# GpSimd's order of decay terms, selectors and clearing, and the placing of early and late scores, in a decoder layer on eight cores

**Profile.** The page is one execution under the profiler, slowest core; times in us unless marked ns, Lnnn a source line. Parts: engine busy times, 40 slices in busy tenths (PEclk is TensorE's granted clock), DMA queues, the critical chain, the costliest instruction groups (busy, mean ns, idle before and its releaser), DMA issues.

```text
span 93.0 us, 2661 instructions; the slowest of 8 cores (92.8 to 93.0 us)
## 1 busy us (share of the span) xinstructions
PE 81.9 (88%) x1069; PEld 49.6 (53%) x1070; DVE 66.7 (72%) x185; ACT 52.1 (56%) x115; POOL 24.0 (26%) x56
## 2 busy tenths in 40 slices
PE   5959892999999999789898999999899899988990
PEld 1315550474454787532345666766566586755470
DVE  5544499969956853789999999999999202257841
ACT  4025166630061623853488899999789968212850
POOL 6348999991000002000342511011010100003000
PEclk9999999999999999999999999999999999999999
DMA  1899913179997894000000000000000000000000
GB/s 31 158 270 277 236 28 149 47 205 204 280 279 229 193 263 179 0 0 0 4 0 0 11 7 0 7 0 0 7 0 0 7 0 0 7 0 0 4 0 28
DMA packets 3308, 7.22 MB, mean 78 GB/s; under 512 B 480, under 2 KB 1504, under 8 KB 3296
## 3 DMA queue, kind: packets, MB, share of 16 engines
q1 hardware_dynamic: 2720, 5.82, 22.4%
q10 hardware_dynamic: 576, 1.24, 6.0%
HBM read 5.76 MB, written 1.30 MB: 76 GB/s over the span
## 4 chain that ended last, share of the span: by engine, by line
PE 51%; DVE 25%; POOL 11%; issue 4%; ACT 3%; DMA 3%; DVEq 0%; POOLq 0%
PE p_y L880 12%; DVE set_max L1322 12%; PE p_sc L828 9%; POOL Kx L462 5%; PE p_mx L808 4%; PE p_mx L594 4%; DMA xin<-in_x 3%; PE p_mx L891 2%; PE p_mx L602 2%; POOL rstd L456 1%; ACT probs L1120 1%; PE p_sc L979 1%; ACT k_part L1017 1%; PE p_mx L880 1%; POOL q_head L467 1%
## 5 line engine op out<-in xcount | busy, mean ns | idle before, releaser
L1322 DVE TENSOR_REDUCE set_max<-p_mx 128x2 f32<-128x802 f32 x32 | 30.2, 986 | 0.9 <-PE p_mx L808 0.5
L1120 ACT ACTIVATE probs<-p_sc 128x512 f32<-128x512 f32 x48 | 27.0, 594 | 3.9 <-PE p_sc L828 3.1
L828 PE MATMUL p_sc<-Qm,Kx 64*128 64x128 bf16 (+1 forms) x208 | 14.4, 219 | 0.5 <-ACT probs L1120 0.4
L880 PE MATMUL p_y<-probs,Vx 128*32 128x128 f32 (+1 forms) x392 | 14.3, 270 | 0.0
L808 PE MATMUL p_mx<-Kx,Qx 64*128 64x401 bf16 x64 | 11.7, 334 | 1.7 <-DVE set_max L1322 1.0
L828 PEld LDWEIGHTS p_sc<-Qm,Kx 64*128 64x128 bf16 (+1 forms) x208 | 8.8, 95 | 6.7 <-ACT probs L1120 2.7
L880 PEld LDWEIGHTS p_y<-probs,Vx 128*32 128x32 f32 (+1 forms) x392 | 9.4, 109 | 2.5 <-ACT probs L1120 0.9
L508 POOL CAST q_terms<-xmax 128x2 bf16<-128x2 f32 x8 | 1.5, 194 | 29.6 <-DVE xmax L1328 29.6
L1017 ACT ACTIVATE k_part<-p_mx,col 128x1024 bf16<-128x1024 f32 (+1 forms) x6 | 5.4, 928 | 4.0 <-PE p_mx L554 2.4
L1238 DVE CUSTOM_DVE_ANT_0 raw<-p_mx,penalty 128x256 f32<-128x256 f32 x16 | 5.7, 419 | 0.8 <-PE p_mx L594 0.8
L534 PE MATMUL p_sc<-warm 128*128 128x512 bf16 x16 | 4.6, 382 | 1.8 <-POOL decay L477 1.8
(11 more groups left out here) (256 smaller groups left out, 154.4 us busy)
## 6 DMA issues: line engine op xcount, KB each, us to landing
scr_k<-k_part SPq DMA_DIRECT2D x3, 400.2 KB, 3.0
Kx<-scr_k ACTq DMA_DIRECT2D x3, 400.2 KB, 8.3
Kx<-scr_k SPq DMA_DIRECT2D x3, 400.2 KB, 9.3
w<-in_w_all SPq DMA_DIRECT2D x1, 960.0 KB, 8.1
ctx_sb<-in_ctxT SPq DMA_DIRECT2D x1, 512.0 KB, 6.6
mask<-in_masks SPq DMA_DIRECT2D x1, 358.0 KB, 4.6
rowb<-in_row_bias SPq DMA_DIRECT2D x1, 324.0 KB, 7.3
ctx_sb<-in_ctxT SPq DMA_DIRECT2D x1, 288.5 KB, 7.0
```

Of the source, the lines that this page charges most:

```text
L828: return pe.matmul(sc_bank(unit(n, s))[0:keys, c0:c0 + OWN], Kx[rows, p, c * P:c * P + keys], Qm[rows, p, :], start=True, stop=True)
L880: mm = pe.matmul(y_bank[part][tile0:tile0 + VCOLS, y0 + q0:y0 + q0 + width], Vx[0:rows, v0:v0 + VCOLS], probs[0:rows, (2 * n + s) % PROBS, ...
L1120: nc.scalar.activation(probs[0:rows, e + s, 0:width], sc_bank(unit(n, s))[0:rows, 0:width], ACT.Exp).then_inc(bank_done, 1)
L1322: nc.vector.tensor_reduce(set_max[:, p % 2, :, u:u + 1], p_mx[:, 2 - 2 * (idx % 2):4 - 2 * (idx % 2), 0:PIECE], AX.X, ALU.max).then_inc(se ...
```

**Timings so far.**

| what | value |
|---|---|
| time, median of 3 runs | 94.98 us (94.84 to 95.03) |
| the profiled execution: its time, its span | 94.76 us, 93.0 us |
| span of the 8 cores | 92.8 to 93.0 us |
| TensorE (PE) busy | 81.9 us, 88% |
| VectorE (DVE) busy | 66.7 us, 72% |
| ScalarE (ACT) busy | 52.1 us, 56% |
| GpSimd (POOL) busy | 24.0 us, 26% |
| mean granted TensorE clock, by core | 0.998 to 1.000 |
| share of the chain that ended last | PE 51%, DVE 25%, POOL 11% |

**Computes.**

```python
x  : (4, 256, 128)   ctx : (4, 1601, 128)   16 heads of 8
# self-attention on layernorm(x)
att = where(causal, q @ k.T / sqrt(8), -inf)
S   = relu(att[:, 0]); S[..., 0] = 0; S *= 1 - eye       # head 0 gives the decay
FF  = cumsum(shift_down(S), axis=1)
att = att - FF                                           # for all heads
keep = rank(FF among causal keys) < min(50, i + 2) | eye # the pruned keys
y   = softmax(where(keep, att, -inf)) @ v
x   = x + y @ w_proj.T + b_proj
# cross-attention
x   = x + softmax(q2 @ k2.T / sqrt(8)) @ v2 @ Wo.T + bo  # k2, v2 from ctx
# experts
x   = x + routed(top 2 of 8) + shared(2)
```

**Patch.** GpSimd cleared pairs 2 to 7 of `Kx`, then spread the selectors, then made `q_head` and decay's terms. Now VectorE clears pairs 2 and 3, GpSimd clears three pairs, makes `q_head` and decay's terms, and then the selectors and the last pair; of `Vx` only the columns of ones and the last chunk are set. On TensorE the second group of early and late scores is issued between the two raw scores of the last two heads of each row group, in the row groups those don't use; the third decay terms and two of the added drops stand elsewhere.

```diff
-            nc.gpsimd.memset(Kx[:, CLEARED_EARLY:NP].bitcast(F32), MINUS_ONES).then_inc(kx_cleared, 1)
+            p0 = CLEARED_EARLY + CLEARED_BETWEEN     # 2 + 2
+            nc.gpsimd.memset(Kx[:, p0:p0 + CLEARED_FIRST].bitcast(F32), MINUS_ONES).then_inc(kx_cleared, 1)   # 3 pairs
             pool.wait_ge(masks_in, 16)
-            nc.gpsimd.tensor_copy(sel[:], ...).then_inc(sel_ready, 1)
             pool.wait_ge(q_kept, 1)
             nc.gpsimd.tensor_tensor(q_head[:], ...).then_inc(heads_ready, 1)
             pool.wait_ge(nff_ready, 1)
             ...
             nc.gpsimd.tensor_tensor(decay[:, 2], ...).then_inc(decay_ready, 1)
+            nc.gpsimd.tensor_copy(sel[:], ...).then_inc(sel_ready, 1)
+            nc.gpsimd.memset(Kx[:, p0 + CLEARED_FIRST:NP].bitcast(F32), MINUS_ONES).then_inc(kx_cleared, 1)
             nc.gpsimd.memset(Vs[:], 1.0).then_inc(const_step, 1)
-            nc.gpsimd.memset(Vx[:], 1.0).then_inc(const_step, 1)
+            nc.gpsimd.memset(Vx[:, D:(NC - 1) * VROW:VH], 1.0).then_inc(const_step, 1)
+            nc.gpsimd.memset(Vx[:, (NC - 1) * VROW:], 1.0).then_inc(const_step, 1)
...
-            def raw_scores(half, groups):
-                if half:
-                    pe.wait_ge(smin_ready, 2 * (groups[-1] + 1))
-                for s in range(2):
-                    for g in groups:
-                        ...
-                mm.then_inc(raw_made, 1)
+            def raw_head(half, s, groups):
+                for g in groups:
+                    rows = slice(g * GROUP, (g + 1) * GROUP)
+                    mm = pe.matmul(raw_bank[g][:, s * T:(s + 1) * T], q_head[rows, 2 * half + s, :], k_sb[rows, :],
+                                   start=True, stop=True)
+                return mm
+            def raw_scores(groups):
+                raw_head(0, 0, groups)
+                raw_head(0, 1, groups).then_inc(raw_made, 1)
+            def raw_beside(groups, early, late):
+                pe.wait_ge(smin_ready, 2 * (groups[-1] + 1))
+                raw_head(1, 0, groups)
+                early_scores(0, (early,), False)
+                late_scores((late,), False).then_inc(tiles_made, 1)
+                raw_head(1, 1, groups).then_inc(raw_made, 1)
...
             late_scores((1, 3), False).then_inc(tiles_made, 1)
-            pe.wait_ge(tiles_made, 1)
-            early_scores(0, (1, 3), False)
-            late_scores((0, 2), False).then_inc(tiles_made, 1)
             less_decay(neg_bank[0][0], 0, False, (2,))
-            raw_scores(1, (0, 1))
             less_decay(neg_bank[0][1], 0, False, (2,))
             less_decay(late_bank[:, 0], 1, False, (2,))
-            raw_scores(1, (2, 3))
+            pe.wait_ge(tiles_made, 1)
+            raw_beside((0, 1), 3, 2)
+            pe.wait_ge(drop0_ready, 1)
+            add_drop(neg_bank[0][0], 0)
+            add_drop(neg_bank[0][1], 0)
+            pe.wait_ge(tiles_made, 2)
+            raw_beside((2, 3), 1, 0)
...
-            pe.wait_ge(drop0_ready, 1)
-            add_drop(neg_bank[0][0], 0)
+            add_drop(late_bank[:, 0], 1)
             pe.wait_ge(smin_ready, 10)
             turn_minima(0)
-            add_drop(neg_bank[0][1], 0)
-            add_drop(late_bank[:, 0], 1)
             add_drop(late_bank[:, 1], 1)
...
+            def clear_keys(p):
+                nc.vector.memset(Kx[:, p].bitcast(F32), MINUS_ONES).then_inc(kx_cleared, 1)
+            clear_keys(CLEARED_EARLY)                          # after q0_sb, before the scores of head 0
             ...                                                # S0, both tiles
+            clear_keys(CLEARED_EARLY + CLEARED_BETWEEN - 1)    # before nff
             dve.wait_ge(ff_made, 1)
```

More of the change, by code:

```diff
@@ L55 @@
 CLEARED_EARLY = 2
+CLEARED_BETWEEN = 2
+CLEARED_FIRST = 3
 def head_of(pair, s):
@@ L425, in _ @@
                 sp.dma_start(scr_k[part, :, 0:S], k_part[:, part, :]).then_inc(k_written[part], 16)
-            sp.wait_ge(kx_cleared, 2)
+            sp.wait_ge(kx_cleared, 5)
             for part, slot in K_SLOTS[0]:
@@ L461, in _ @@
             pool.wait_ge(ln_done, ALL_TILES)
-            nc.gpsimd.memset(Kx[:, CLEARED_EARLY:NP].bitcast(F32), MINUS_ONES).then_inc(kx_cleared, 1)
+            p0 = CLEARED_EARLY + CLEARED_BETWEEN
+            nc.gpsimd.memset(Kx[:, p0:p0 + CLEARED_FIRST].bitcast(F32), MINUS_ONES).then_inc(kx_cleared, 1)
             pool.wait_ge(masks_in, 16)
-            nc.gpsimd.tensor_copy(sel[:], sel_mask.unsqueeze(2).to_broadcast([H, H // 2, P])).then_inc(sel_ready, 1)
             pool.wait_ge(q_kept, 1)
@@ L477, in _ @@
             nc.gpsimd.tensor_tensor(decay[:, 2], decay_left[:], decay[:, 1], ALU.subtract).then_inc(decay_ready, 1)
+            nc.gpsimd.tensor_copy(sel[:], sel_mask.unsqueeze(2).to_broadcast([H, H // 2, P])).then_inc(sel_ready, 1)
+            nc.gpsimd.memset(Kx[:, p0 + CLEARED_FIRST:NP].bitcast(F32), MINUS_ONES).then_inc(kx_cleared, 1)
             nc.gpsimd.memset(Vs[:], 1.0).then_inc(const_step, 1)
-            nc.gpsimd.memset(Vx[:], 1.0).then_inc(const_step, 1)
-            pool.wait_ge(const_step, 4)
+            nc.gpsimd.memset(Vx[:, D:(NC - 1) * VROW:VH], 1.0).then_inc(const_step, 1)
+            nc.gpsimd.memset(Vx[:, (NC - 1) * VROW:], 1.0).then_inc(const_step, 1)
+            pool.wait_ge(const_step, 5)
             pool.wait_ge(rows_in, 16)
@@ L585, in minus_part @@
                 mm.then_inc(k_minus, 1)
-            def raw_scores(half, groups):
-                if half:
-                    pe.wait_ge(smin_ready, 2 * (groups[-1] + 1))
-                for s in range(2):
-                    for g in groups:
-                        rows = slice(g * GROUP, (g + 1) * GROUP)
-                        mm = pe.matmul(raw_bank[g][:, s * T:(s + 1) * T], q_head[rows, 2 * half + s, :], k_sb[rows, :],
-                                       start=True, stop=True)
-                mm.then_inc(raw_made, 1)
+            def raw_head(half, s, groups):
[13 more added lines that the diff above has]
+                raw_head(1, 1, groups).then_inc(raw_made, 1)
             def cross_values(n, chunks=slice(None)):
@@ L662, in _ @@
             pe.wait_ge(k_split, len(KHALVES) * 2 + 1)
-            raw_scores(0, (0, 1))
+            raw_scores((0, 1))
             pe.wait_ge(k_split, len(KHALVES) * 3)
-            raw_scores(0, (2, 3))
+            raw_scores((2, 3))
             early_scores(0, (0, 2), False)
             late_scores((1, 3), False).then_inc(tiles_made, 1)
-            pe.wait_ge(tiles_made, 1)
-            early_scores(0, (1, 3), False)
-            late_scores((0, 2), False).then_inc(tiles_made, 1)
             less_decay(neg_bank[0][0], 0, False, (2,))
-            raw_scores(1, (0, 1))
             less_decay(neg_bank[0][1], 0, False, (2,))
             less_decay(late_bank[:, 0], 1, False, (2,))
-            raw_scores(1, (2, 3))
+            pe.wait_ge(tiles_made, 1)
[5 more added lines that the diff above has]
+            raw_beside((2, 3), 1, 0)
             def turn_minima(half):
@@ L719, in turn_sums @@
                 return pe.transpose(o, ysT[:, quad, :], ident[:])
-            pe.wait_ge(drop0_ready, 1)
-            add_drop(neg_bank[0][0], 0)
+            add_drop(late_bank[:, 0], 1)
             pe.wait_ge(smin_ready, 10)
             turn_minima(0)
-            add_drop(neg_bank[0][1], 0)
-            add_drop(late_bank[:, 0], 1)
             add_drop(late_bank[:, 1], 1)
-            pe.wait_ge(tiles_made, 2)
+            pe.wait_ge(tiles_made, 3)
             ready_scores(0)
@@ L735, in _ @@
             turn_minima(1)
-            pe.wait_ge(tiles_made, 3)
+            pe.wait_ge(tiles_made, 4)
             early_scores(1, (1, 3), False).then_inc(tiles_made, 1)
@@ L739, in _ @@
                 add_drop(bank, 0)
-            pe.wait_ge(tiles_made, 4)
+            pe.wait_ge(tiles_made, 5)
             pe.wait_ge(sexp_ready, 3)
@@ L1035, in _ @@
                     split_keys(part, half)
-            act.wait_ge(kx_cleared, 2)
+            act.wait_ge(kx_cleared, 5)
             for part, slot in K_SLOTS[1]:
@@ L1065, in _ @@
             nc.scalar.activation(bv_wide[:], p_w[:, 0:P], ACT.Copy).then_inc(bv_ready, 1)
-            act.wait_ge(const_step, 4)
+            act.wait_ge(const_step, 5)
             act.wait_ge(ycT_made["s"], 1)
```

**Estimate beforehand.** TensorE, fed by GpSimd, was taken to set the pace; the second turn of the minima, at 28.30, was to come near 26.85. 94.98 - 1.45 gave 93.5 us, with 93.0 to 94.3 in 8 of 10 cases.

**Effect.** Faster: a run takes 1.4% less time than it did.

| | before | after |
|---|---|---|
| time, median | 94.96 us (94.84 to 95.03) | 93.67 us (93.44 to 93.77) |
| ratio | | 0.9855, 95% interval 0.9814 to 0.9896 |
| the profiled execution: its time, its span | 94.76 us, 93.0 us | 93.57 us, 91.8 us |
| GpSimd busy | 24.0 us | 21.4 us |
| VectorE busy | 66.7 us | 67.7 us |

Executions over 1.5% above the fastest of their kernel (one of four here, 96.18 us, with one core at a lower granted clock) count in medians and not in ranges and ratios; without it the median after is 93.57 us.

What follows compares the result with a forecast made beforehand.

Steps and rivals of the forecast that it cites:

- GpSimd's order: Ahead of raw scores: three cleared pairs instead of six end decay's terms near 13.5 instead of 16.0; TensorE's 1.82 us idle disappear.
- VectorE's clears: Early in VectorE's program: two clears cost about 0.71 us each and fit into idle times of 1.14 and 1.07 us.
- feared triple length: VectorE's clears beside GpSimd's take about 2.1 us each, push nff back by 2.1 us; about 95.6 us; slower 0.05.
- VectorE's minima start 0.75 us earlier: At the top-50 search: VectorE no longer waits 0.77 us for raw scores; its minima start 0.75 us earlier, staying its own bound.
- the last block of raw scores: On TensorE: it starts near 22.65 instead of 23.77, one drop before the first turn; second turn near 26.85 instead of 28.30.
- Nothing behind it takes it back: Behind the second turn: the 1.45 us gained stay, since the values, the projections and the maxima all follow from it.
- Raw scores are there before the penalty: Ahead of VectorE's minima: ScalarE's splits of the keys end about 1.4 us earlier, so raw scores are there before the penalty.

**Why the prediction was right in the total, and which steps missed.**

The prediction was 93.5 us, 1.45 us less than before; the median was 93.67 us, and the ratio makes it 1.4 us less (its interval: 1.0 to 1.8 us less). Its main step was shown, but it missed two terms, 0.34 us more gained up to the second turn of the minima and 0.37 us lost at the experts. They nearly cancel, and that the total fits so closely is luck.

**The main cause, as forecast: GpSimd's order.** GpSimd cleared for 4.26 us before it made decay's terms, and TensorE stood idle for 1.82 us until 16.00 us. With 2.18 us of clearing the last term was done at 13.57 us, before TensorE asked for it, and the idle time was gone. With GpSimd's and VectorE's part of the change alone the second turn of the minima came 1.51 us earlier, counted from the start of nff, the input of VectorE's search; with the whole change 1.79 us; with TensorE's part alone 0.53 us. So GpSimd's order, with VectorE's two clears and the smaller clearing of Vx that belong to it, makes up some 85% of what is won up to there; in this share are the some 0.5 us of the shorter drop and penalty below. The scores in row tiles with the moved drops add 0.28 us to it, half of what they bring by themselves.

**VectorE's clears, as forecast.** They were put at 0.71 us each in idle times of 1.14 and 1.07 us. They took 0.75 us and left 0.27 and 0.20 us; nff started 7.29 us after the first statistics, as before. The feared triple length, which would have made the kernel slower, didn't come.

**"VectorE's minima start 0.75 us earlier": mis-sized.** The forecast took VectorE's wait for TensorE's raw scores (0.77 us) as all that could be won and left VectorE's own chain as it was. From nff the first minimum came 1.28 us earlier (9.70 us before, 8.42 after). The missing 0.5 us are drop and penalty, VectorE's last two instructions ahead of the minima, 0.84 and 0.56 us before and 0.42 each after. Before, they ran beside GpSimd's additions of two tensors; the change has GpSimd done with these earlier. Wherever such an addition was running when drop or penalty began, VectorE's instruction was longer by the rest of the addition less 0.14 us (0.56 gave 0.42, 0.41 gave 0.26, 0.28 gave 0.14, 0.18 gave 0.03). With the additions put back beside them, penalty was at 0.56 us again, drop at 0.47, and the last addition of the kernel came 0.18 us later. The whole 0.42 us of drop were not brought back by an experiment, but they went without one: with TensorE's part alone and GpSimd and VectorE as before, nff came 1.8 us later on one core (granted TensorE clock 0.964), so that drop began after both additions, and it took 0.42 us and not 0.84.

Behind the first minimum the forecast was nearly right: from the start of the last block of raw scores to the second turn it had 0.33 us to win, and 0.25 us were won; the block itself started 1.53 us earlier and not 1.12, as VectorE's minima were earlier.

On drop and penalty, the Trainium skill, "SBUF — State Buffer", section "Who interferes with whom", says that a VectorE instruction with two inputs in SBUF contends with a GpSimd instruction that reads SBUF, one with at most one such input does not, and that the shared port pair is an exclusive lock. The traces agree for drop and penalty against additions, and for nff, which has one input in PSUM and kept its 0.42 us beside GpSimd's q_head. They don't agree for GpSimd's scaling of bq_row, which reads SBUF too: with another 0.37 us of it to run, penalty kept its 0.42 us, and the scaling took 0.71 us and not 0.54.

**"Nothing behind it takes it back": this step failed.** The gain of 1.79 us reached the experts, and there VectorE stood still for 0.41 us instead of 0.04 ahead of the logits, with all its waits met, on all cores. The two clears had moved VectorE's program by two instructions. With one instruction less the logits started on time and MAX8 behind them started 0.14 us late; with two more (each clear in two halves) the whole 0.37 us were saved. Counted in the instructions that the trace lists, the place is the same in these kernels (number 187, counted from zero), and in the last one it lies ahead of a wait that is not yet met. So what costs is a place that VectorE reaches after a fixed number of instructions, and whether it is seen depends on what the engine would do there. In the kernel before, the instruction at this place was not late; there the logits and MAX8 (0.47 us) may have covered it, which no run shows. A transfer of instructions, 8 KB on DMA queue 14, also moves with VectorE's number of instructions: it started 1.06 to 1.34 us after the logits before, 0.65 to 0.94 us after them with the change, and 1.16 to 1.19 us ahead of them with two instructions more. A boundary in the loading of VectorE's program would fit both, but it is not shown as the cause: with the change the transfer starts only when the standstill is over, and with two instructions more it starts 1.0 us before instruction 187. Why the place lies there stays open. The Trainium skill, "Runtime: NRT & Kernel Launch", section "Instruction fetch mechanics", says that each engine's instructions are refilled in blocks of 256 and that the cost of crossing a boundary is mostly hidden. A boundary would fit the moving transfer; the 0.37 us, if they are its cost, were not hidden here.

**"Raw scores are there before the penalty": true on cores whose context comes in time, and only there.** TensorE makes the cross keys from the context ahead of its wait for decay, and that wait had covered up late context. Before, on core 3, a late context cost TensorE 0.38 us and shortened the wait for decay to 1.20 us, and the rest of the kernel came no later:

```profile
10.82 1.96 PE L554 MATMUL p_mx<-ctx_sb,w 128*128 128x512 f32 x4 [0.38 <-issue]
...
15.89 0.39 PE L534 MATMUL p_sc<-warm 128*128 128x512 bf16 x1 [1.20 <-POOL decay L477]
```

After, on core 0, 0.32 us of the same wait go on to the first minimum, and from there to the end (TensorE, then VectorE):

```profile
10.74 1.95 PE L559 MATMUL p_mx<-ctx_sb,w 128*128 128x512 f32 x4 [0.32 <-issue]
```
```profile
19.20 0.42 DVE L1257 CUSTOM_DVE_ANT_0 raw<-p_mx,penalty 128x256 f32<-128x256 f32 x1 [0.34 <-PE p_mx L596]
```

The last addition comes 86.27 us after the first statistics on core 0, and 85.95 on core 3. With GpSimd's part alone, on a chip where one core's context came so late that TensorE waited 1.01 us, that core's last addition came 87.46 us after them, and 86.22 to 86.23 on the two cores with context in time.

**What to carry to other kernels.**

When an engine off the chain holds up the one on it, sort its list by who waits for what, and count the gain only up to the next bound; then look at the bound itself, since instructions of the engine you moved may have been hindering it. Taking out a wait also takes out the slack that hid late transfers: look at the slowest core's inputs before and after. If a gain shrinks far behind the change, on an engine whose waits are all met, compare that engine's idle time instruction by instruction, and try the change with an instruction more or less.

**What the runs showed of the hardware that was not expected.**

- VectorE's two-input instructions from SBUF (drop, penalty; 0.424 us alone) last longer by the remaining time of a GpSimd addition already running, less 0.14 us: 0.03 to 0.42 us in the cases above. Beside GpSimd's one-input scaling of bq_row, which ran for another 0.37 us, penalty kept its 0.42 us; the scaling took 0.71 us there, and 0.54 to 0.55 where neither drop nor penalty ran.
- VectorE's program has a place, ahead of instruction 187 of those the trace lists (counted from zero), where it stands still for 0.37 us. It cost 0.37 us with the whole change, 0.14 with one instruction less and nothing with two more; before the change it didn't show.
- A transfer of instructions on DMA queue 14 keeps to VectorE's program: it started 1.06 to 1.34 us after the logits before, 0.65 to 0.94 us after them with two more VectorE instructions, and 1.16 to 1.19 us ahead of them with four more.
